# Five unread TensorE products after each unit of the first row maxima

**Trace summary.** The page is one execution under the profiler, slowest core; times in us unless marked ns, Lnnn a source line. Parts: engine busy times, 40 slices in busy tenths (PEclk is TensorE's granted clock), DMA queues, the critical chain, the costliest instruction groups (busy, mean ns, idle before and its releaser), DMA issues.

```text
span 565.2 us, 13117 instructions
## 1 busy us (share of the span) xinstructions
PE 484.7 (86%) x4823; PEld 283.2 (50%) x4823; DVE 418.1 (74%) x861; ACT 344.0 (61%) x648; POOL 269.0 (48%) x471
## 2 busy tenths in 40 slices
PE   1989997678687797898788897989999999899896
PEld 1446653233333343343244343448999999645344
DVE  4888749998979889779988767674656666786442
ACT  4546664036657577476457866666666666765872
POOL 3796653435736448437446988750200000066750
PEclk9999999555979999898799998999999999999999
DMA  8899987724424245234225548864544442457632
GB/s 260 281 235 253 311 299 265 242 86 140 128 71 131 80 142 152 77 103 145 85 60 176 182 151 270 315 164 113 145 129 111 100 104 58 131 192 199 204 120 74
DMA packets 97958, 91.62 MB, mean 162 GB/s; under 512 B 30855, under 2 KB 88967, under 8 KB 97887
## 3 DMA queue, kind: packets, MB, share of 16 engines
q1 hardware_dynamic: 88856, 72.56, 42.9%
q0 software_dynamic: 5152, 14.53, 8.4%
q10 hardware_dynamic: 3888, 3.70, 2.1%
HBM read 43.92 MB, written 40.50 MB: 149 GB/s over the span
## 4 chain that ended last, share of the span: by engine, by line
PE 59%; DVE 21%; ACT 9%; DMA 4%; issue 4%; POOL 3%; SPq 0%; DVEq 0%; ACTq 0%; POOLq 0%
PE ps L1486 10%; PE ps L1597 9%; DVE mx L1066 9%; PE ps L1352 9%; PE ps L1466 6%; PE ps L1587 6%; ACT pr_all L963 6%; PE ps L1514 4%; PE ps L1588 3%; DVE mx L1061 3%; PE ps L1389 2%; PE ps L1383 2%; PE ps L1496 2%; PE ps L1461 1%; ACT ysb L899 1%
## 5 line engine op out<-in xcount | busy, mean ns | idle before, releaser
L963 ACT ACTIVATE pr_all<-ps 128x512 f32<-128x512 f32 x320 | 179.0, 598 | 92.3 <-PE ps L1466 90.3
L1066 DVE TENSOR_REDUCE mx<-ps 128x2 f32<-128x768 f32 (+1 forms) x192 | 157.6, 862 | 20.1 <-PE ps L1389 18.6
L1466 PE MATMUL ps<-qs,ks 64*128 64x512 f16 (+3 forms) x512 | 107.6, 316 | 18.2 <-ACT pr_all L963 15.4
L775 POOL TENSOR_SCALAR_AFFINE_SELECT pr_all<-pr_all 128x256 f32<-128x256 f32 (+1 forms) x168 | 70.3, 446 | 94.5 <-ACT pr_all L963 94.2
L1486 PE MATMUL ps<-pr_all,vt 128*17 128x512 f32 (+1 forms) x992 | 82.3, 451 | 0.2 <-DVE yqp L1115 0.2
L1389 PE MATMUL ps<-ks,qs 64*128 64x384 f16 (+3 forms) x512 | 77.2, 332 | 0.0
L1383 PE MATMUL ps<-step,pick 64*128 64x128 bf16 (+1 forms) x640 | 55.1, 224 | 23.5 <-DVE mx L1066 18.7
L1466 PEld LDWEIGHTS ps<-qs,ks 64*128 64x128 f16 x512 | 35.9, 97 | 58.7 <-ACT pr_all L963 41.7
L814 POOL DMA_INDIRECT w_low<-sorted_results,pos x16 | 15.3, 957 | 98.6 <-ACT pr_all L963 96.0
L1383 PEld LDWEIGHTS ps<-step,pick 64*128 64x128 bf16 x640 | 28.0, 98 | 67.7 <-DVE mx L1066 36.2
L1597 PE MATMUL ps<-vt,pr_all 128*128 x312 | 57.4, 273 | 0.8 <-DVE pr_all L1268 0.7
(11 more groups left out here) (222 smaller groups left out, 911.8 us busy)
## 6 DMA issues: line engine op xcount, KB each, us to landing
qs<-q_parts SPq DMA_DIRECT2D x64, 100.0 KB
ks<-k_parts SPq DMA_DIRECT2D x64, 96.0 KB
sorted_rows<-ecmp POOLq DMA_DIRECT2D x10, 512.0 KB, 5.7
sorted_results<-pr_all SPq DMA_DIRECT2D x39, 128.0 KB, 1.9
k_parts<-pr_all SPq DMA_DIRECT2D x16, 256.0 KB, 2.7
q_parts<-pr_all SPq DMA_DIRECT2D x16, 256.0 KB, 2.6
w_h<-in_L_ffn_W_dram SPq DMA_DIRECT2D x16, 256.0 KB, 3.4
w_l<-in_L_ffn_W_dram SPq DMA_DIRECT2D x16, 256.0 KB
```

What stands on the lines that cost most here:

```text
L775: pool.affine_select(out=v, in_=v, compare_op=ALU.is_ge, fill=0.0, base=0, pattern=[[0, blocks], [1, P]], channel_multiplier=-1).then_inc( ...
L963: act.activation(dst, src, ACT.Exp, scale=SCORE).then_inc(exp_made, 1)
L1066: last = dve.tensor_reduce(mx[:, n1 % 2, :, 2 * g + c, t], ps[:, 2 * (u % 2):2 * (u % 2) + 2, c0:c0 + w], AX, ALU.max)
L1466: last = pe.matmul(dst[:, c0:c0 + w], ks[rows, p, 2 * g + i, t * P:(t + 1) * P], qs[rows, p, 2 * g + i, t * P:S], start=not masked, stop=T ...
```

**Old kernel.**

- median of three runs: 567.78 us (566.5 to 569.16)
- profiled execution, its time: 566.97 us
- its span: 565.2 us
- mean granted TensorE clock: 0.943 of full speed
- TensorE products busy: 484.7 us, 86%
- VectorE busy: 418.1 us, 74%
- ScalarE busy: 344.0 us, 61%
- GpSimd busy: 269.0 us, 48%
- chain that ended last, by engine: TensorE 59%, VectorE 21%, ScalarE 9%, DMA 4%, issue 4%

**Computes.**

```python
xn = _layernorm(x, axis=-1)
x = x + attn(xn, ...) + ffn(xn, ...)

# attention
kqv = x @ W_kqv + b_kqv
attn = jnp.einsum('bqhd,bkhd->bhqk', q, k) * (1.0 / jnp.sqrt(jnp.float32(D)))
bias = slopes[:, None, None] * jnp.tril(rel)      # rel = j - i
bias = jnp.where(j > i, NEG_INF, bias)
attn = jax.nn.softmax(attn + bias[None], axis=-1)
y = jnp.einsum('bhqk,bkhd->bqhd', attn, v).reshape(b, s, e)
return y @ W_proj + b_proj

# feed-forward: each expert takes its T/E likeliest tokens, each token has one expert
gate = jnp.where(tok2exp == e, weights, 0.0)
out = out + gate[:, None] * (jax.nn.gelu(xt @ W1[e], approximate=False) @ W2[e])
```

**Patch.** Behind each of the fourteen units of that loop TensorE computes five products of a 128x128 identity in fp16 with 256 columns of the normalised rows, all into PSUM bank 5, where nobody reads them. No semaphore is added.

```diff
             for u in range(EARLY, NG * NU):
                 max_unit(0, u // NU, u % NU)
+                for j in range(5):
+                    pe.matmul(bank[5][:, 0:E], id16[:, :], xnp[:, j, 0:E], start=True, stop=True)
             pe.wait_ge(xb_made, 1)
             turn_max(0)
             pe.wait_ge(c_made, 1)
```

**Outcome.** Slower: a run takes 0.58% more time than it did.

With the change the kernel took 570.48 us (median of 42 executions, 567.72 to 573.95) against 567.28 us before (42 executions, 564.05 to 571.45). The ratio is 1.0058, 95% interval 1.0042 to 1.0073: slower by 3.2 us. The profiled execution took 568.4 us, with a span of 566.6 us and a mean granted clock of 0.960 (before 0.943). So the clock is higher and the kernel slower.

What follows compares the result with a forecast made beforehand. The prediction took VectorE to pace the loop at about 1.16 us per unit, with TensorE's clock deciding whether the added products fit. It summed 567.8 + 0.5 (late units) - 1.0 (clock held longer) = 567.3 us, range 564.3 to 569.8.

Steps and rivals of the forecast that it cites:

- VectorE sets the pace of the loop, and the five products fit under it at full clock: Loop: VectorE takes about 1.16 us per unit; TensorE's unit plus five products about 0.95 us at full clock.
- The estimate of 0.95 us for a unit with its products: Loop, TensorE at full clock: 0.4 us for a unit plus 0.55 us for its five products.
- No fall of the clock, or two units at half clock: Loop: gapless TensorE work either keeps the clock up or leaves two units at half clock; 0 to 1.5 us lost.
- the 1.9 us of the estimate: Loop, TensorE at half clock: a unit and its five products, making each unit 0.7 us late.
- The clock gained falls again behind the loop, with 0 to 2 us won at most: After the loop TensorE has little to do; if the clock holds longer, short score-starting pieces win 0 to 2 us.
- The way to the slower side would be a clock that stays at half in the loop: Through most of the loop: eight units 0.7 us late each, end at 573 us; chance 0.12 of over 0.5% slower.
- The sum, "567.8 + 0.5 - 1.0": Whole kernel: 567.8 us, plus 0.5 for late units in the loop, minus 1.0 won behind it, gives 567.3 us.
- "the change removes nothing, it adds 70 products": Loop: 14 x 5 = 70 products of 256 columns added, each 0.11 us at full clock; nothing removed.

Runs made afterwards that it cites:

- the first seven: The changed kernel with the five 256-column products only behind the first seven of the fourteen units; 570.81 us against 568.31 before, ratio 1.0050 [1.0019, 1.0082].

**Why the prediction was wrong.**

Forecast were 567.3 us, within 564.3 to 569.8, most likely no difference; measured were 570.48 us and a ratio of 1.0058 [1.0042, 1.0073].

**The main cause is that the program of TensorE became 140 instructions longer, not what the 70 products do.** TensorE's code comes in packets of 16,384 bytes over the same DMA engines as the data, and a packet's place in the program decides which transfer it meets. Two runs show it from both sides. The kernel before with 140 idle instructions at the very start and an untouched loop was slower by 1.0042 [1.0015, 1.0068]. The whole change plus 116 such instructions, which makes one block exactly, took 1.0000 [0.9978, 1.0022] of the time of before.

**Where it shows.** In all four traces with a shift of 140 instructions (the change twice, 8-column products in its place, idle instructions at the start alone) a code fetch falls into the gather of the experts' results near 540 us, and VectorE then waits 3.40, 3.19, 3.16 and 3.53 us for it. In the kernel before and in the five kernels with a shift of 70 or 256 instructions it waits 1.69 to 1.93 us. The 1.6 us of longer waiting (3.40 against 1.76) are not all lost. From 531 us, ahead of the gathers, to the end the changed kernel falls behind by another 0.9 us, in the three other traces with 140 instructions it is 0.7 to 1.0 us, and none of the five kernels with 70 or 256 falls behind there. The fetch has moved from one gather to another: in the kernel before and the two with 256 instructions a fetch lies in VectorE's wait for the gather ahead of this one, and that wait is 3.55, 3.40 and 3.47 us; in the other seven traces none does, and it is 2.41 to 2.63 us. The gather ahead is not on the chain of waits that ends last (there ScalarE works, 536.37 to 538.94 us before), the later one is.

With a shift of 70 instructions, by five products behind seven of the fourteen units, a fetch met a transposing load instead (5.7 us in place of 4.3 us), TensorE's clock fell after the longer wait, and 3 us were lost there in the trace of the first seven. The Trainium skill, page "Runtime: NRT & Kernel Launch", section "Instruction fetch mechanics", says that the code is refilled in 16 KiB blocks of 256 instructions and that crossing such a boundary is "mostly hidden". The blocks agree with the traces (0.64 MB in 39 fetches before; 256 instructions more add one fetch and leave the next three within 0.5 us of their times). The rest holds here for TensorE itself, whose unexplained waits did not grow (2.6 us the longest before, 2.6 and 2.5 us with the change), but not for the transfers that a block meets.

**What stays open.** The larger part of the loss, about 2.3 us of the 3.2 us, has no fixed place in the traces. The traced execution of the changed kernel was a short one (568.4 us). Over its 44 recorded executions the long ones have the lower clock: the six above 573 us a mean of 0.949, the eleven below 568.5 us one of 0.958. So low stretches differ from one execution to the next. In the trace of the kernel before with 140 idle instructions, 4.1 us longer than that of the kernel before, one such stretch (0.50 from 350 to 358 us, where the kernel before is back at 1.00 from 354 us) goes with 2.8 us of the loss. Since the kernel with the full block didn't lose, the shift may be what makes the costly stretches more frequent; a fetch ahead of such a stretch was seen in two traces, at the transposing load above, and for the change itself the link is argued, not shown. The mean clocks do not settle it: with the products in the loop it is 0.955 for the change (44 executions) and 0.958 with the full block (12), but without them it is 0.944 with the 140 idle instructions (10) and 0.943 without (21). That a fetch delays a transfer by holding one of the 16 DMA engines for its 0.9 us is also inferred, from their falling together.

Point by point:

- *VectorE sets the pace of the loop, and the five products fit under it at full clock*: right. VectorE's five units took 5.78 us (pieces of 4.65 and 1.13 us) with and without the change. The estimate of 0.95 us for a unit with its products, taken from 48 products of the projection, was low, 1.09 us were measured, and 1.16 us still covered it.
- *No fall of the clock, or two units at half clock*: right. The clock stood at 1.00 from 98 to 113 us, where it had been 0.50, and no unit came late. Only with the products behind the last seven units alone did one set run at half clock: it and its unit took 1.94 us from start to start, near the 1.9 us of the estimate, and VectorE's next piece came 0.5 us late. The Trainium skill, page "Trainium Architecture — The Big Picture", section "The five engines, in one table", has TensorE at 1.2 GHz cold and 2.4 GHz once it has been busy; the two levels agree with the 0.50 and 1.00 of the trace.
- *The clock gained falls again behind the loop, with 0 to 2 us won at most*: right for the place (0.50 in 116 to 126 us), and the win was 0.3 us at 115 us.
- *The way to the slower side would be a clock that stays at half in the loop*: this did not happen. The slower side was reached by another way.
- *The sum, "567.8 + 0.5 - 1.0"*: this step failed. It priced the products as work of TensorE and through the clock, and "the change removes nothing, it adds 70 products" had no term for the 140 instructions as code. The terms that it had were small: nothing was lost to late units where it had 0.5 us, and 0.3 us were won where it had 1.0 us. The missing term is the whole loss: 2.4 us (1.0042) with the shift alone, and with the products in the loop 3.2 us (1.0058) that a whole block brings to nothing (1.0000).

**What to carry to other kernels.**

Whatever adds or removes instructions early in a long stream moves all later code fetches of that engine. Before a change of half a per cent is put down to what the instructions do, run the old kernel with as many idle instructions in a wait at its start, and the new one filled up to a whole block of 256. A raised clock is worth little in a stretch that another engine paces: here 15 us at full in place of half clock won 0.3 us. Where the last transfers of a kernel are waited for, look which code fetches fall among them.

**What was not expected of the hardware.**

- One code fetch of 16,384 bytes among the gathers goes with 1.6 us more of waiting (3.40 against 1.76 us), though the packet itself lasts 0.9 us. In the transposing loads it goes with 1.4 us more (5.68 against 4.26 us).
- 70 idle instructions in a wait of 11.9 us at the start made the kernel 0.49% slower [1.0023, 1.0074]; 256 of them made it no slower (0.9994).
- The five products of 256 columns took 0.72 us at full clock, and 1.18 us on the chain when they ran once at half clock.
- Behind an idle time of TensorE of 2.39 us, ahead of a stage in which it is never idle, the clock went from 1.00 to 0.50 for 3.4 us inside that stage; after 1.03 us of idle time in the same place it stayed at 1.00.
